# The second expert weights of a routed feed-forward layer: copied by VectorE for each tile, or read in place by TensorE at an address from a register

## The chip, the cores and the metric

One core of one Trainium2 chip. The metric is the device time of one execution in microseconds; the median of three runs stands for a kernel.

## The reference

Two blocks over x of 32 sequences of 128 tokens of 128 features: gated cross-attention and a quantised feed-forward with a convolution, then a gated patch layer and a layer of routed experts. All that matters here is the last:

```python
gate_logits = xs @ Wg                                   # 4096 tokens, 8 experts
weights, sel = jax.lax.top_k(gate_logits, TOP_K)        # TOP_K = 2
weights = jax.nn.softmax(weights)
h = relu(einsum('td,edf->etf', xs, W1) + b1)            # 128 -> 512
out_e = einsum('etf,efd->etd', h, W2) + b2              # 512 -> 128
out = sum over k of weights[t, k] * out_e[sel[t, k], t]
```

In the routed layer each token goes through two of the eight experts only, with float32 weights.

## The kernel before, in words

The kernel is one program written out by hand for five engines: every wait stands in the code, and each engine works its instructions in the order in which they stand. For each engine a function `slot` is called 16 times for each of 11 groups of four sequences (`program`). While the last sequences pass, the routed layer begins.

The rows of tokens, sorted by expert, lie in `xe_d` in DRAM. They are worked in TILES = 71 tiles of 128 rows (64 full ones and up to 7 more for the parts that don't fill). Which expert a tile has is known on the chip alone: VectorE plans it, into `tile_at`, in two parts. The first plan covers FULL = 41 tiles and is made before the tiles begin; the second is made while tiles 26 to 34 are worked (L1600 and on: `all_counts`, `all_bins` and so on, each a chain of small operations that wait for one another). SP reads the row number of a tile from `tile_at` into a register and loads its rows, up to 8 tiles ahead.

A tile i passes the engines like this:
- TensorE transposes its rows (L748), ScalarE copies the result (L1005).
- VectorE reads the expert's number into a register (`expert`, L344) and copies the first weights and bias of that expert, 128x516, from `eW1` to `w1_now`, one of four buffers (L1331, `take_weight`).
- TensorE makes the first product, four matmuls of 128x128x128 in float32 (L756); each shows as two weight loads and two products in the trace, so x8.
- ScalarE adds the bias and takes the relu (L1015, x4).
- VectorE copies the second weights, 128x512, from `eW2` to `w2_now`, one of four buffers (L1344).
- TensorE makes the second product, four matmuls (L770, x8 in the trace), whose result is summed in one bank.
- VectorE adds the expert's second bias (L1338) into `ye`, one of four buffers, and turns the rows' result numbers into integers (L1348).
- POOL scatters the result to `ye_d` (L570).

In the code each engine has a function `tile(i, j)`, which holds several tiles' steps: TensorE's is first product of tile i, transposition of tile i + 2, second product of tile i - 2; VectorE's is bias of tile i - 3, first weights of tile i + 2, second weights of tile i, row numbers of tile i - 1. Tiles 0 to 25 are worked inside the slots, two a slot (`tile_of`); from SLOT_STEPS = 26 on a plain loop calls `tile`. When tile 55 is stored, ScalarE issues six loads of results (L1125), and from tile 65 on VectorE adds the loaded results to `x_res` between the tiles (`add`, L1598). The last two groups of results are loaded when all tiles are stored (L1130), added, and stored by SP.

A wait is `wait_ge` or, where a count of zero needs none, `need` (L28). The registers that keep the last eight tiles' expert numbers belong to VectorE alone (`experts`); `expert_before` (L350) copies one of these to a fresh value for an address. A load of a register from memory with its range test shows as TENSOR_LOAD, FUSED_REGOPS and SEQ_ASSERT, the calculation of an address as FUSED_REGOPS.

Of the kernel before, what the change touches and what calls it, by code (L numbers as in the profile page):

```python
# [23 lines left out]
def need(eng, sem, count):  # L24

    if isinstance(count, int) and count <= 0:
        return
    eng.wait_ge(sem, count)  # L28
# [15 lines left out]
def build(nc, a, out):  # L44
    B, S, D = a["x"].shape
# [5 lines left out]
    E = a["L1_ffn_Wg"].shape[1]  # L51
# [8 lines left out]
    FFC = FF // 128  # L60
# [4 lines left out]
    FULL = 2 * FIRST * S // 128 - (E - 1)  # L65
# [20 lines left out]
    with ctx:  # L86
        def sb(name, shape, dtype=F32):
            return ctx.enter_context(nc.sbuf_tensor(name, shape, dtype))

        def sem(name):  # L90
            return ctx.enter_context(nc.semaphore(name))
# [105 lines left out]
        def part(n):  # L197
            taken[0] += n
            assert taken[0] <= 2 * GB * H * JN
            return flat[:, taken[0] - n:taken[0]]  # L200
# [17 lines left out]
        assert taken[0] <= half_G  # L218
        taken[0] = half_G
        hbT = part(4 * FFC * 128).rearrange("p (i c s) -> p i c s", i=4, c=FFC)  # L220
        w2_now = part(4 * FFC * D).rearrange("p (i c d) -> p i c d", i=4, c=FFC)
        ye = part(4 * D).rearrange("p (i d) -> p i d", i=4)
        wv = attnT[:, :, :, :].rearrange("p a c s -> p a (c s)")
        prep_flat = attnT[:, :, :, :].rearrange("p a c s -> p (a c s)")
# [20 lines left out]
        eW2 = sb("eW2", [128, E, FFC, D])  # L245
# [27 lines left out]
        XT_BANK, H_BANK, Y_BANK = (SC0, PT), (SC1, GC), (VO, YH)  # L273
# [11 lines left out]
        ld = {n: sem(f"loaded_{n}") for n in ld_names}  # L285
# [25 lines left out]
        m = {n: sem(n) for n in names}  # L311
# [3 lines left out]
        def valid(b, n=B):  # L315
            return not isinstance(b, int) or 0 <= b < n
# [24 lines left out]
        def expert(eng, i, j):  # L341

            at = tile_at[0:1, 1, i:i + 1] if isinstance(i, int) else tile_at[0:1, 1, bass.ds(i, 1)]
            e = eng.value_load(at, min_val=0, max_val=E - 1)  # L344
            eng.reg_mov(experts[eng.engine][j % 8], e)
            return e

        def expert_before(eng, j, lag):

            return eng.snap(experts[eng.engine][(j - lag) % 8], min_val=0, max_val=E - 1)  # L350
# [35 lines left out]
        def program(eng, slot):  # L386
# [5 lines left out]
            for g in range(-2, NG + 1):  # L392
# [1 line left out]

        counts = {e.engine: e.alloc_register(f"count_{i}") for i, e in enumerate((nc.vector, nc.gpsimd))}
        experts = {e.engine: [e.alloc_register(f"expert_{i}_{j}") for j in range(8)]
                   for i, e in enumerate((nc.vector,))}
        block = ctx.enter_context(nc.Block())


# [254 lines left out]
        def a_job(n):  # L655

            r = (n - 6) % 4
            return (n - 6) // 4, 8 * (r // 2) + r % 2
# [12 lines left out]
        def _(pe):  # L671
            for n in range(EARLY):
# [3 lines left out]
                if n < 2:  # L676
# [3 lines left out]
                    for i in range(4):  # L680
                        mm = pe.transpose(b8[:, 128 * i:128 * i + 128], wq[:, 128 * (4 * n + i):128 * (4 * n + i) + 128], ident[:, :])
                elif n < 6:
                    if n == 2:
                        pe.wait_ge(ld["wk"], 16)
                    for i in range(4):
                        h2_, c = 2 * (n - 2) + i // 2, i % 2
                        mm = pe.transpose(b8[:, 128 * i:128 * i + 128], wk[:, c, 128 * h2_:128 * h2_ + 128], ident[:, :])
                elif n < 14:
# [3 lines left out]
                    c, h0 = a_job(n)  # L692
                    r = 64 * (h0 % 2)
                    for i in range(4):
                        h = h0 + 2 * i
                        mm = pe.matmul(b8[:, 128 * i:128 * i + 128], wkT[r:r + 64, h // 2, 128 * c:128 * c + 128],
                                       wqT[r:r + 64, h // 2, :], start=True, stop=True)
                else:
                    pe.wait_ge(ld["nullk"], 32)
                    for i in range(H // 2):  # L700
                        mm = pe.matmul(b8[:, 2 * i:2 * i + 2], wqT[:, i, :], nullk[:, :], start=True, stop=True)
# [42 lines left out]
            def transpose_rows(i, j):  # L744

                pe.wait_ge(m[f"xt_in{i % 8}"], 16 * (i // 8) + 16)
                need(pe, m["xT_in"], i - 1)
                pe.transpose(XT_BANK[j % 2][:, 0:128], xt[:, i % 8, 0:D], ident[:, :]).then_inc(m["xT_out"], 1)  # L748

            def tile(i, j, n=TILES):  # L750
                if valid(i, n):
                    pe.wait_ge(m["xT_in"], i + 1)
                    pe.wait_ge(m["w1_in"], i + 1)
                    need(pe, m["hbT_in"], i - 1)
                    for c in range(FFC):
                        mm = pe.matmul(H_BANK[j % 2][:, 128 * c:128 * c + 128], w1_now[:, j % 4, 128 * c:128 * c + 128],  # L756
                                       xtT[:, j % 2, :], start=True, stop=True)
                    mm.then_inc(m["h_out"], 1)
                if valid(i + 2, n):
                    transpose_rows(i + 2, j + 2)  # L760
                if valid(i - 2, n):
                    pe.wait_ge(m["hbT_in"], i - 1)
                    pe.wait_ge(m["w2_in"], i - 1)
                    need(pe, m["ye_in"], i - 3)
                    if i == 2:
                        pe.wait_ge(m["oT_ready"], 4 * B)
                    if i == 3:
                        pe.wait_ge(m["y_taken"], B)
                    for c in range(FFC):
                        mm = pe.matmul(Y_BANK[j % 2][:, 0:D], hbT[:, (j + 2) % 4, c, :], w2_now[:, (j + 2) % 4, c, :], start=(c == 0), stop=(c == FFC - 1))  # L770
                    mm.then_inc(m["y_out"], 1)

            def first_rows():

                pe.wait_ge(m["exp_ready"], 4 * B)
                pe.wait_ge(m["pT_ready"], 4 * B)
                pe.wait_ge(m["V_ready"], V_JOBS)
                pe.wait_ge(m["tiles_known"], 1)
                transpose_rows(0, 0)
                transpose_rows(1, 1)  # L780

            def tile_of(s, i):

                n = 2 * s + i - FIRST_STEP
                if n >= 0:
                    tile(n, n % 4)

            def slot(g, k, q, b, s):
# [54 lines left out]
                if s == FIRST_STEP // 2 - 1:  # L843
                    first_rows()
# [103 lines left out]
            for i in range(SLOT_STEPS, TILES + 2):  # L948
                tile(i, i % 4)
                if i == SLOT_STEPS + 1:  # L950
                    pe.wait_ge(m["so_far_ready"], B)
                    pe.wait_ge(m["pos_taken"], B)
                    pe.matmul(POS, ones_bf[:, :], so_far[:, :], start=True, stop=True).then_inc(m["n_done"], 1)
# [180 lines left out]
        def _(dve):  # L1134
            step = chain(dve, prep_chain, 0)

            for n in A_JOBS:
                c, h0 = a_job(n)
# [89 lines left out]
            n = [0]  # L1228
# [97 lines left out]
            def take_weight(i):  # L1326

                e = expert(dve, i, i)
                need(dve, m["h_out"], i - 3)
                need(dve, m["hbT_in"], i - 3)  # L1330
                dve.tensor_copy(w1_now[:, i % 4, :], eW1[:, e, :]).then_inc(m["w1_in"], 1)  # L1331

            def tile(i, j, n=TILES):
                if valid(i - 3, n):
                    e = expert_before(dve, i, 3)
                    dve.wait_ge(m["y_out"], i - 2)
                    need(dve, m[f"ye_st{(i - 3) % 4}"], 16 * ((i - 3) // 4))
                    dve.tensor_tensor(ye[:, (j + 1) % 4, :], Y_BANK[(j + 1) % 2][:, 0:D], b2r[:, e, :], ALU.add).then_inc(m["ye_in"], 1)  # L1338
                if valid(i + 2, n):
                    take_weight(i + 2)  # L1340
                if valid(i, n):
                    e = expert_before(dve, i, 0)
                    need(dve, m["y_out"], i - 3)
                    dve.tensor_copy(w2_now[:, i % 4, :, :], eW2[:, e, :, :]).then_inc(m["w2_in"], 1)  # L1344
                if valid(i - 1, n):
                    dve.wait_ge(m["xT_out"], i)
                    need(dve, m[f"ye_st{(i - 1) % 4}"], 16 * ((i - 9) // 4 + 1))
                    dve.tensor_copy(row_out[:, (i - 1) % 8, :], xt[:, (i - 1) % 8, D:DX]).then_inc(m["out_id"], 1)  # L1348

            def tile_of(s, i):  # L1350

                n = 2 * s + i - FIRST_STEP
                if n == -1:
                    dve.wait_ge(ld["moe"], 16 * (3 + E))
                    dve.wait_ge(m["V_done"], V_JOBS)
                    dve.wait_ge(m["s_done"], 4 * B)
                    take_weight(0)
                    take_weight(1)
                if n >= 0:
                    tile(n, n % 4)  # L1360
# [291 lines left out]
```

## Time and profile before

| | |
|---|---|
| median of three runs | 861.08 us (856.96 to 863.77) |
| the profiled execution's own time | 860.79 us |
| its span, first to last instruction | 858.3 us |
| mean granted TensorE clock | 0.965 |
| TensorE busy | 779.9 us, 91% |
| VectorE busy | 623.6 us, 73% |
| ScalarE busy | 567.8 us, 66% |
| POOL busy | 427.1 us, 50% |

The profile is of one execution. PE is TensorE's matmuls, PEld its weight loads, which overlap them, DVE VectorE, ACT ScalarE; a q behind an engine's name is its sequencer or its queue of transfers. Register, wait and issue instructions are not counted as busy time. Times of a row are microseconds from the span's start unless they are called ns.

### The profile page before, as it was taken

How to read it: one execution, taken by the hardware profiler on the slowest of the kernel's cores; microseconds unless marked ns; L12 is line 12 of the kernel's file. 1: busy time of each engine (PE TensorE's matmuls, PEld its weight loads, DVE VectorE, ACT ScalarE, POOL GpSimd, SP SyncE). 2: the span in 40 equal slices, each digit the busy share in tenths (PEclk: the TensorE clock that was granted, in tenths of full speed). 3: DMA queues.
4: the chain of work that ended last, by engine and by line, in shares of the span. 5: the costliest groups of instructions: out<-in, count | busy, mean ns of one | idle time of the engine just before them, and what ended most of it. 6: DMA issues, size and time to landing. Idle time of an engine off the chain costs nothing.

```text
span 858.3 us, 22660 instructions
## 1 busy us (share of the span) xinstructions
PE 779.9 (91%) x6036; PEld 671.0 (78%) x6036; DVE 623.6 (73%) x2464; ACT 567.8 (66%) x2236; POOL 427.1 (50%) x881
## 2 busy tenths in 40 slices
PE   6899999999999999999999999998887798979982
PEld 6888888878788788888878878886665698979982
DVE  2845777877777777777777777788877676666567
ACT  4588776777777677677777767766565255646661
POOL 3022245555555455555655554555455455745542
PEclk9899999999999999999999999999798799999997
DMA  5401000000000000000000000021501011222265
GB/s 190 141 19 41 10 8 16 15 15 19 19 18 15 19 16 15 16 15 15 19 17 16 12 15 11 12 87 34 159 11 36 13 46 57 76 79 74 72 207 153
DMA packets 44324, 39.20 MB, mean 46 GB/s; under 512 B 10737, under 2 KB 38123, under 8 KB 44123
## 3 DMA queue, kind: packets, MB, share of 16 engines
q1 hardware_dynamic: 34792, 24.12, 9.9%
q0 software_dynamic: 4320, 8.89, 3.2%
q10 hardware_dynamic: 5088, 4.76, 1.7%
q8 instruction: 51, 0.84, 0.4%
q14 instruction: 73, 0.60, 0.2%
HBM read 25.69 MB, written 12.06 MB: 44 GB/s over the span
## 4 chain that ended last, share of the span: by engine, by line
PE 63%; DVE 11%; issue 9%; ACT 8%; POOL 5%; DMA 1%; DVEq 1%; ACTq 1%; POOLq 0%; SPq 0%
PE bank L740 10%; PE bank L836 7%; PE bank L741 7%; PE bank L808 7%; PE bank L742 7%; PE bank L816 5%; PE bank L756 4%; PE bank L770 4%; PE bank L942 4%; ACT probs L1050 3%; PE bank L916 1%; DVE ffn L1529 1%; ACT V L1069 1%; DVE qs L1530 1%; DVE x_res L1598 1%
## 5 line engine op out<-in xcount | busy, mean ns | idle before, releaser
L563 POOL TENSOR_SCALAR var_x<-mv_x 128x1 f32<-128x1 f32 x96 | 34.9, 364 | 264.7 <-DVE mv_x L1223 263.7
L1050 ACT ACTIVATE probs<-bank,neg_top 128x78 f32<-128x78 f32 x512 | 157.4, 322 | 5.3 <-DVE neg_top L1379 5.2
L1036 ACT ACTIVATE probsT<-bank 78x512 f32<-78x512 f32 x128 | 75.8, 592 | 118.0 <-PE bank L816 117.5
L1050 ACT ACTIVATION_READ_ACCUMULATOR probs<-bank,neg_top 128x1 f32 x512 | 104.9, 205 | 0.0
L570 POOL DMA_INDIRECT ye_d<-G,row_out x71 | 71.6, 1008 | 56.6 <-DVE G L1338 47.2
L808 PE MATMUL bank<-G,hT 128*128 128x312 f32 x256 | 94.3, 451 | 0.5 <-ACT G L1085 0.5
L1379 DVE TENSOR_REDUCE neg_top<-bank 128x4 f32<-128x312 f32 x128 | 59.9, 468 | 46.2 <-PE bank L808 44.8
L836 PE MATMUL bank<-probsT,V 78*64 78x128 f32 x1024 | 86.6, 291 | 2.9 <-ACT V L1069 2.3
L740 PE MATMUL bank<-ctxT_hi,A_lo 128*128 128x308 f32 x256 | 86.9, 340 | 1.2 <-DVE ctxT_lo L1448 1.2
L770 PE MATMUL bank<-G 128*128 128x128 f32 x568 | 77.0, 279 | 8.8 <-DVE G L1338 6.7
L816 PEld LDWEIGHTS bank<-ident,probs 128*78 128x78 f32 x512 | 58.7, 120 | 30.3 <-DVE probs L1390 2.9
L1015 ACT ACTIVATE G<-bank,w_now 128x128 f32<-128x128 f32 x284 | 80.8, 377 | 1.1 <-PE bank L756 1.1
L756 PE MATMUL bank<-xtT,w_now 128*128 128x128 f32 x568 | 78.1, 282 | 3.3 <-ACT G L1015 2.5
L816 PE MATMUL bank<-ident,probs 128*78 128x128 f32 x512 | 78.3, 276 | 1.1 <-DVE probs L1390 0.9
L742 PE MATMUL bank<-ctxT_hi,A_hi 128*128 128x308 f32 x256 | 79.0, 309 | 0.0
L770 PEld LDWEIGHTS bank<-G 128*128 128x128 f32 x568 | 69.9, 194 | 11.6 <-issue 11.6
L741 PE MATMUL bank<-ctxT_lo,A_hi 128*128 128x308 f32 x256 | 78.7, 307 | 0.0
L628 POOL DMA_INDIRECT xe_d<-xs,row_now x64 | 70.4, 1100 | 13.9 <-issue 11.0
L836 PEld LDWEIGHTS bank<-probsT,V 78*64 78x64 f32 x1024 | 55.0, 139 | 26.5 <-issue 26.2
L756 PEld LDWEIGHTS bank<-xtT,w_now 128*128 128x128 f32 x568 | 70.7, 196 | 4.7 <-issue 3.2
L1390 DVE TENSOR_TENSOR probs<-probs,rden 128x312 f32<-128x312 f32 x128 | 62.0, 485 | 4.4
L740 PE MATMUL bank<-wv_hi,ctxv_lo 128*128 128x256 f32 x192 | 64.2, 334 | 0.7 <-ACT V L1069 0.6
(266 smaller groups left out, 2185.1 us busy)
## 6 DMA issues: line engine op xcount, KB each, us to landing
xt<-xe_d SPq DMA_DIRECT2D x71, 64.5 KB, 1.8
patch<-ctx SPq DMA_DIRECT2D x34, 77.0 KB
rows<-ctx SPq DMA_DIRECT2D x30, 77.0 KB
G<-L_ffn_W SPq DMA_DIRECT2D x1, 2048.0 KB, 8.2
out<-x_res SPq DMA_DIRECT2D x8, 256.0 KB, 2.3
wv_lo<-ye_d ACTq DMA_DIRECT2D x3, 512.0 KB, 5.6
ye_d<-G,row_out POOLq DMA_INDIRECT x71, 2.3
G<-L_xattn_Wkv SPq DMA_DIRECT2D x1, 1024.0 KB, 6.0
```

What stands on the lines that cost most here:

```text
L570: pool.indirect_dma_start(ye_d, bass.IndirectOffsetOnAxis(ap=row_out[:, i % 8, :], axis=0), ye[:, i % 4, :], None)\
L740: pe.matmul(o, w_lo, x_hi, start=first, stop=False)
L741: pe.matmul(o, w_hi, x_lo, start=False, stop=False)
L742: return pe.matmul(o, w_hi, x_hi, start=False, stop=last)
L756: mm = pe.matmul(H_BANK[j % 2][:, 128 * c:128 * c + 128], w1_now[:, j % 4, 128 * c:128 * c + 128], xtT[:, j % 2, :], start=True, stop=True)
L770: mm = pe.matmul(Y_BANK[j % 2][:, 0:D], hbT[:, (j + 2) % 4, c, :], w2_now[:, (j + 2) % 4, c, :], start=(c == 0), stop=(c == FFC - 1))
L808: pe.matmul(SC[s % 2][:, 0:QH * JN], hT[:, k % 2, :], G[:, g % 2, k, QH * q:QH * q + QH, :].rearrange("p h j -> p (h j)"), start=True, sto ...
L816: mm = pe.transpose(PT[0:JN, 128 * i:128 * i + 128], probs[:, t % 3, i, :], ident[:, :])
L836: mm = pe.matmul(AT[half_of:half_of + DH, S * (i // 2):S * (i // 2) + S], V[:, vb, QH * qt + i, :], probsT[:, t % 2, i, :], start=True, st ...
L1015: ins = act.activation(hbT[:, (j + 3) % 4, c, :], H_BANK[(j + 1) % 2][:, 128 * c:128 * c + 128], ACT.Relu, bias=w1_now[:, (j + 3) % 4, FF ...
L1036: act.activation(probsT[:, t % 2, :, :].rearrange("p h s -> p (h s)"), PT[0:JN, :], ACT.Copy)\
L1050: ins = act.activation(probs[:, s % 3, i, :], SC[s % 2][:, JN * i:JN * i + JN], ACT.Exp, bias=neg_top[:, s % 2, i:i + 1], accum_out=den[:, ...
```

## The change

VectorE's copy of the second weights and its buffers `w2_now` are gone. TensorE's second product reads `eW2` itself, as the moving operand, at an address worked out from a register. For that TensorE gets eight registers of its own, reads the expert's number ahead of each tile's first product (for tile 41 behind a wait for the second plan), and takes the number of two tiles before ahead of the second product. TensorE waits once, ahead of tile 0, for the loads of the expert weights.

```diff
-        w2_now = part(4 * FFC * D).rearrange("p (i c d) -> p i c d", i=4, c=FFC)
...
         experts = {e.engine: [e.alloc_register(f"expert_{i}_{j}") for j in range(8)]
-                   for i, e in enumerate((nc.vector,))}
+                   for i, e in enumerate((nc.vector, nc.tensor))}
...
             def tile(i, j, n=TILES):
                 if valid(i, n):
+                    if i == FULL:
+                        pe.wait_ge(m["tiles_known"], 2)
+                    expert(pe, i, i)
                     pe.wait_ge(m["xT_in"], i + 1)
                     pe.wait_ge(m["w1_in"], i + 1)
                     need(pe, m["hbT_in"], i - 1)
...
                 if valid(i - 2, n):
                     pe.wait_ge(m["hbT_in"], i - 1)
-                    pe.wait_ge(m["w2_in"], i - 1)
+                    e = expert_before(pe, i, 2)
                     need(pe, m["ye_in"], i - 3)
...
                     for c in range(FFC):
-                        mm = pe.matmul(Y_BANK[j % 2][:, 0:D], hbT[:, (j + 2) % 4, c, :], w2_now[:, (j + 2) % 4, c, :], start=(c == 0), stop=(c == FFC - 1))
+                        mm = pe.matmul(Y_BANK[j % 2][:, 0:D], hbT[:, (j + 2) % 4, c, :], eW2[:, e, c, :], start=(c == 0), stop=(c == FFC - 1))
...
                 pe.wait_ge(m["tiles_known"], 1)
+                pe.wait_ge(ld["moe"], 16 * (3 + E))
                 transpose_rows(0, 0)
...
                     take_weight(i + 2)
-                if valid(i, n):
-                    e = expert_before(dve, i, 0)
-                    need(dve, m["y_out"], i - 3)
-                    dve.tensor_copy(w2_now[:, i % 4, :, :], eW2[:, e, :, :]).then_inc(m["w2_in"], 1)
```

## Rows read from the trace of the kernel before

**Rows 1.** The page: busy time (share of the span), and the chain by engine.

```profile
PE 779.9 (91%) x6036; PEld 671.0 (78%) x6036; DVE 623.6 (73%) x2464; ACT 567.8 (66%) x2236; POOL 427.1 (50%) x881
...
PE 63%; DVE 11%; issue 9%; ACT 8%; POOL 5%; DMA 1%; DVEq 1%; ACTq 1%; POOLq 0%; SPq 0%
```

**Rows 2.** Sums by stage: stretch, length, busy time of each engine, granted clock, transfers.

```profile
core 0: us, PE busy (x) PEld busy (x) DVE busy (x) ACT busy (x) POOL busy (x), PEclk, DMA share, GB/s
...
700.00:743.00 43.00, 38.04 (x326) 37.03 (x325) 26.56 (x111) 25.85 (x100) 25.37 (x31) 0.96 0.20 58
743.00:777.00 34.00, 29.24 (x239) 27.03 (x238) 22.95 (x86) 17.51 (x69) 15.29 (x16) 1.00 0.26 74
777.00:820.00 43.00, 42.87 (x383) 42.86 (x384) 26.62 (x94) 29.48 (x114) 23.74 (x24) 1.00 0.26 74
```

**Rows 3.** Timeline, dense stage: start, length, engine, line, operation.

```profile
786.10 0.29 DVE L1338 TENSOR_TENSOR G<-bank,b2r 128x128 f32<-128x128 f32 x1
...
787.40 1.14 ACT L1015 ACTIVATE G<-bank,w_now 128x128 f32<-128x128 f32 x4
...
787.69 1.06 PE L756 MATMUL bank<-xtT,w_now 128*128 128x128 f32 x8
...
788.69 1.06 PE L770 MATMUL bank<-G 128*128 128x128 f32 x8
...
789.58 1.06 PE L756 MATMUL bank<-xtT,w_now 128*128 128x128 f32 x8
```

**Rows 4.** Timeline of VectorE: a tile in the planned stage, one at the tail.

```profile
775.47 0.50 DVE L1344 COPY G<-eW 128x512 f32 x1
775.89 0.13 DVE L1348 CAST row_out<-xt 128x1 uint32<-128x1 f32 x1
...
837.73 0.42 DVE L1344 COPY G<-eW 128x512 f32 x1
838.06 0.14 DVE L1348 CAST row_out<-xt 128x1 uint32<-128x1 f32 x1
```

**Rows 5.** 743 to 777: a group of instructions, and TensorE's waits (total, times, longest).

```profile
L1344 DVE COPY G<-eW 128x512 f32 x14 | 6.8, 486 | 0.0
...
PE bank L770 <- DVE G L1338: 3.6, 5, 1.3
```

**Rows 6.** Timeline: last weights' load, second plan's end. Waits: ScalarE behind its issues.

```profile
601.48 7.20 SPq L485 DMA_DIRECT2D b2r<-L_ffn_b  x1
...
769.38 0.17 DVE L1300 TENSOR_SCALAR tile_at<-V 1x30 int32<-1x30 f32 x1
...
ACT xtT L1005 <- issue: 4.2, 1, 4.2
```

**Rows 7.** Sequencer instructions by line: ns min/median/max, first and last start.

```profile
L344 DVEq TENSOR_LOAD <-tile_at x71: 299/305/611, 669.7 to 834.1; - x71
L344 DVEq FUSED_REGOPS  x71: 183/190/216, 670.3 to 835.1; - x71
L344 DVEq SEQ_ASSERT  x71: 23/23/35, 670.5 to 835.3; - x71
...
L345 DVEq MOVE  x67: 36/36/43, 682.0 to 835.4; - x67
...
L1344 DVEq FUSED_REGOPS  x67: 57/57/57, 688.9 to 837.9; - x67
...
L493 SPq TENSOR_LOAD <-tile_at x71: 262/272/482, 653.8 to 822.6; - x71
L493 SPq FUSED_REGOPS  x71: 152/152/194, 654.4 to 822.9; - x71
...
L28 SPq EVENT_SEMAPHORE  x63: 17/17/17, 676.4 to 824.0; - x63
...
L28 PEldq EVENT_SEMAPHORE  x3: 51/51/51, 784.5 to 784.8; - x3
```

**Rows 8.** Timeline of the tail.

```profile
841.25 1.13 PE L770 MATMUL bank<-G 128*128 128x128 f32 x8 [0.52 <-DVE G L1338]
...
843.37 0.28 DVE L1338 TENSOR_TENSOR G<-bank,b2r 128x128 f32<-128x128 f32 x1
...
846.49 0.37 ACTq L1130 DMA_DIRECT2D w_out<-ye_d  x1
```

## The prediction

> **What bounds the kernel now.** I read the page's busy shares first, then its chain of waits, then the sums by stage, and last the timeline of two tiles. TensorE is busy 91% of the span and holds 63% of the chain that ended last, VectorE 11% [rows 1]. The change touches only the expert tiles (71 tiles, from about 670 us on), so the question is what bounds these. The stages [rows 2] give three answers:
> - 670 to 743 us: the tiles run between the slots of the attention program (the code puts 26 of them there, two to a slot). In the row shown, 700 to 743, TensorE is busy 38.04 of 43.00 us.
> - 743 to 777: tiles alone, with VectorE planning the rest of the tiles beside them. TensorE is busy 29.24 of 34.00 us, while VectorE, by its in-order list of short operations, sets the pace.
> - 777 to 820: TensorE is busy 42.87 of 43.00 us. The first product of a tile starts at 787.69, that of the next at 789.58 [rows 3], so a tile takes 1.90 us and VectorE waits. Nothing taken from VectorE is worth anything here. Anything put on TensorE's instruction stream counts as soon as it no longer fits in these 1.90 us.
>
> The reader is to see in these rows which engine has no idle time, since only there work added or removed changes the time.
>
> **The change, part by part.** Durations are those of the profiled execution: span 858.3 us, own time 860.79 (2.5 us lie around the span), 0.3 us under the median of 861.08. I add the sum to 860.8.
>
> *1. VectorE loses one copy of 128x512 a tile.* What it is worth is not its 0.50 us of duration but the distance from its start to that of the next operation: 775.47 to 775.89, 0.42 us; at the tail 837.73 to 838.06, 0.33 us [rows 4]. Between 743 and 777 VectorE makes 14 such copies [rows 5] (one a tile, 34.0 us / 14 = 2.4 us a tile), so at most 14 x 0.41 = 5.7 us go. TensorE's floor of 14 x 1.90 = 26.6 us allows that: 34.0 - 5.7 = 28.3. In this stage TensorE waited for VectorE's bias addition 5 times, 3.6 us [rows 5]; that is the part seen most directly, so the gain lies between 3.6 and 5.7; I take 4.5 if nothing else binds. Between 777 and 820 it is worth 0. In the 26 tiles between slots at most 26 x 0.33 = 8.6 us go, and none if VectorE's copy is never last; VectorE has 11% of the chain [rows 1], so I take 1 us. At the tail the last second product (841.25) waited for VectorE's result of two tiles before, and the last addition stands at 843.37 only because VectorE works through its list; store, gather and final additions hang on it [rows 8]. From 837 back to 830 six copies of 0.33 us are in that list, 2.0 us; the products themselves (0.9 us each) leave 1.6 us of that.
>
> *2. The wait on the copy goes, and the wait on the weights' load is new.* TensorE no longer waits for a copy; its remaining wait in that place is for the bias addition, which is the later one already [rows 5]. The new wait on the loads stands once, ahead of tile 0. The last load was issued at 601.5 us, 69 us ahead of the first tile [rows 6], and VectorE waits for the same count already: 0, and no gain either. The wait for the second plan at tile 41: VectorE ends the plan at 769.55 us [rows 6], and what has to wait for it, tile 41's first product, lies in the dense stage after 777: 0. If it were late, the load of that tile's rows by SP, which waits for the same, would be later still.
>
> *3. TensorE's stream gains register work, each tile.* It is (a) a load of the expert's number with its range test, ahead of the tile's first product; (b) a copy of the number two tiles old and, because each of the four products reads another address, four address calculations ahead of the second product. The stream is in order, so behind the load stands the whole tile: its first product, the next transposition, the second product, and with them ScalarE, VectorE and POOL. No register instruction of TensorE is in the trace, so I bound it by other engines. VectorE's same load: 305 + 190 + 23 + 36 ns, 0.55 us; SP's: 272 + 152 ns, 0.42 us and the test. VectorE's address calculation: 57 ns [rows 7]. All this runs on the sequencer while the array works off what was issued, so it is hidden as long as the sequencer's work for a tile, S, stays under 1.90 us. There is room: the first product of 789.58 waits for activations that ended at 788.54 (787.40 + 1.14), and the second product of 788.69 for a bias addition that ended at 786.39 (786.10 + 0.29), so the waits are met 0.9 to 2.3 us ahead and the stream can be issued early [rows 3].
>
> Low end of S, at VectorE's and SP's prices with 0.05 us from one to the next: three waits 0.4, load 0.5 to 0.75, addresses 0.036 + 4 x 0.057 + 5 x 0.05 = 0.5; S = 1.4 to 1.65. High end: a plain wait takes 51 ns on TensorE, against 17 on SP, and three waits in a row start within some 0.3 us (784.5 to 784.8), that is about 0.14 us apart [rows 7]: each sequencer instruction there costs some 34 ns more than elsewhere and 0.085 us until the next. Then three waits 0.41; load 0.554 + 4 x (0.034 + 0.085) = 1.03; addresses 0.264 + 5 x 0.119 = 0.86; S = 2.3. If all of it scales by three as the wait does, S is 3 or more. I take 2.2, near the sum at TensorE's own rate, because that is the only one of TensorE's own rows.
>
> Page against row, here: the Trainium skill (Advanced Engine Details and Errata, section Clock Domains) has the sequencers of SP and TensorE at the same 1.2 GHz and VectorE's at 0.96, by which TensorE's register work would cost what SP's does and S would be about 1.4. The row on the wait speaks against it, 51 ns to 17, so I do not go by it.
>
> **The sum at S = 2.2.** From 777 us on TensorE paces some 27 tiles (30 from tile 41 on, less three beside the stop of 4.2 us in which ScalarE only issues loads [rows 6]): 27 x 0.3 = +8.1. From 743 to 777 14 x 2.2 = 30.8 instead of 34.0: -3.2 (VectorE's own 28.3 is no longer the bound). Between slots the mean is 73 / 26 = 2.8 us a tile, so the sequencer has time on average, but the two tiles of a slot run close together; half of the tiles pay 0.3: 13 x 0.3 = +4 (bounds: 0 and 26 x 0.3 = 8), less 1 from VectorE. Tail: -1 (of the 1.6). Together +6.9, so 860.8 + 6.9 = 867.7 us. With S from 2.05 to 2.4 the same sum runs from 863 to 876.
>
> **Rivals.**
> *A. The cover holds (faster).* S stays under 1.90, TensorE's register work is free, and only VectorE's savings show: -1 between slots, -4.5 in the planned stretch, 0 in the dense one, -1.6 at the tail, -7.1: 853.7 us; with 5.7 in the planned stretch and 2.5 between slots, 851. For it: every measured register instruction is short, and the stream is issued ahead. Against it: TensorE's waits are three times those of SP. It decides at S = 1.90. This is the one on the other side.
> *B. The products with an address from a register are themselves issued slowly.* Now a product goes out with no visible sequencer time: between the three waits that start within 0.3 us lie a first product's 16 instructions and a transposition's two [rows 7]. If each of the 8 per tile costs one sequencer instruction of at least 51 ns, S is 2.2 + 0.4 = 2.6. Then the dense stage gives 27 x 0.7 = +19, the planned one 14 x 2.6 - 34.0 = +2.4, the slots 26 x 0.7 = 18, of which half falls into idle time, +9, the tail 0: +30, 891 us. Against it: VectorE's and SP's instructions with register addresses run in their usual durations. The Trainium skill (TensorE: Matmul & The Clock Gate, section Wait — 56ns, not 53.3ns?) says that products normally bypass the sequencer's program and cost about 62 ns each if they do not; by that, 8 x 0.062 = 0.5 us would stand where I have 0.4, and the time would be about 895 us. No run here shows it yet.
> *C. Both savings and costs are hidden*, or cancel: the time stays within 3 us of 861. That is part of the forecast's lower and A's upper spread.
>
> The clock I leave as it is: the planned stage, with its gaps, was granted the full clock, 1.00, the 2.4 GHz level [rows 2].
>
> **How the numbers follow.** Forecast (S between 1.95 and 2.45) 0.42; A 0.36; B 0.22. One percent, 8.6 us, is about what a measurement of this kernel can tell from no change. A centres on -0.8%, so it gives 0.16 to faster and 0.20 to the same; the forecast centres on +0.8% and gives 0.22 to the same and 0.20 to slower; B is slower. Together 0.16, 0.42, 0.42. The range runs from A's middle to B's: 851 to 892. The likeliest case alone has 863 to 876.
>
> **What would show each step.** In the profile after: the copy from eW is gone from VectorE, and TensorE's queue shows a load, a test and four address calculations a tile; their durations give S at once. Right: from 780 to 815 the first product's starts lie over 1.95 us apart, TensorE is busy about 86% there, with its idle time laid to issue and not to another engine. A: the starts stay 1.90 apart, and the dense stage begins 4 to 6 us earlier. B: the second product's four pairs lie further apart than the first product's, or the starts are 2.5 us apart. The step about VectorE is wrong if the planned stretch doesn't shrink although S is small. I am wrong altogether if the stages before 670 us change.

## The result, and the profile of the kernel after

The changed kernel takes 855.05 us (median of 6 runs, 853.22 to 855.73), the kernel before beside it 861.77 us (856.96 to 863.87): a ratio of 0.9926, 95% interval 0.9901 to 0.9952. It is faster by 0.7%, 6.7 us, where 0.8% slower, 867.7 us, had been forecast; rival A, the cover that holds, had 853.7. The profiled execution took 854.07 us (span 852.3) beside 860.79 (858.3) of before.

Busy time and the chain by engine, on the page after [rows 1]:

```profile
PE 774.6 (91%) x6036; PEld 667.0 (78%) x6036; DVE 598.4 (70%) x2393; ACT 568.8 (67%) x2236; POOL 426.1 (50%) x881
...
PE 64%; DVE 9%; ACT 9%; issue 8%; POOL 4%; DMA 2%; SPq 1%; ACTq 1%; DVEq 1%; POOLq 0%
```

VectorE has lost its 71 instructions (2464 to 2393) and 25.2 us of busy time, and the span is 6.0 us shorter. So about a quarter of what left VectorE reached the end.

The sums by stage after [rows 2]:

```profile
700.00:743.00 43.00, 37.98 (x338) 36.93 (x337) 22.36 (x103) 25.62 (x98) 25.76 (x32) 1.00 0.22 61
743.00:777.00 34.00, 31.76 (x278) 30.99 (x277) 19.30 (x76) 21.31 (x84) 18.37 (x19) 1.00 0.31 86
777.00:820.00 43.00, 40.23 (x361) 40.07 (x360) 17.05 (x65) 27.26 (x106) 21.76 (x22) 1.00 0.36 101
```

From 743 to 777 TensorE works 31.76 us where it worked 29.24, and issues 278 instructions of products where it issued 239: the stretch runs faster, so the dense stage begins earlier and ends ahead of 820, which is why the third row now has idle time.

In the dense stage nothing has become slower. TensorE's timeline of two dense tiles after [rows 3]:

```profile
784.57 1.06 PE L758 MATMUL bank<-xtT,w_now 128*128 128x128 f32 x8
785.46 0.27 PE L747 MATMUL bank<-ident,xt 128*128 128x128 f32 x1
785.57 1.06 PE L772 MATMUL bank<-eW,G 128*128 x8
786.46 1.06 PE L758 MATMUL bank<-xtT,w_now 128*128 128x128 f32 x8
...
787.46 1.06 PE L772 MATMUL bank<-eW,G 128*128 x8
788.36 1.06 PE L758 MATMUL bank<-xtT,w_now 128*128 128x128 f32 x8
```

First products start 1.89 and 1.90 us apart, as before, and the second product with its address from a register (L772) takes the same 1.06 us as the first (L758) and follows it without a gap.

TensorE's sequencer instructions after, by line (ns minimum, median, maximum) [rows 7], which no trace of before could show:

```profile
L343 PEldq TENSOR_LOAD <-tile_at x71: 295/301/683, 673.0 to 830.8; - x71
L343 PEldq FUSED_REGOPS  x71: 146/151/165, 673.6 to 831.3; - x71
L343 PEldq SEQ_ASSERT  x71: 18/18/28, 673.9 to 831.5; - x71
...
L344 PEldq MOVE  x71: 29/29/37, 674.0 to 831.5; - x71
...
L349 PEldq MOVE  x71: 29/29/29, 679.0 to 835.0; - x71
...
L772 PEldq FUSED_REGOPS  x284: 46/46/51, 679.1 to 835.5; - x142
...
L28 PEldq EVENT_SEMAPHORE  x1144: 51/51/669, 22.3 to 831.6; - x191
```

Beside them, from the kernel before, waits of ScalarE and VectorE (L28), and SP's address calculation and copy (L496):

```profile
L28 ACTq EVENT_SEMAPHORE  x942: 17/17/1207, 21.9 to 836.8; - x189
L28 DVEq EVENT_SEMAPHORE  x578: 21/21/50, 22.3 to 842.3; - x193
...
L496 SPq FUSED_REGOPS  x71: 37/42/48, 654.7 to 824.0; - x71
L496 SPq MOVE xt<-xe_d x71: 29/29/45, 654.8 to 824.1; - x71
```

The reader is to see that the wait is the exception: 51 ns on TensorE, where it is 17 on SP and ScalarE and 21 on VectorE. The test (151 ns) and the copy (29) take on TensorE what they take on SP (152 and 29), the load (301) lies between SP's 272 and VectorE's 305 [rows 7], and an address calculation (46) between SP's 42 and VectorE's 57. The Trainium skill (Advanced Engine Details and Errata, section Clock Domains), which the prediction had set aside, has the sequencers of SP and TensorE at 1.2 GHz and VectorE's at 0.96, a ratio of 0.8. The trace agrees for four kinds of instruction: test, assertion, copy and address calculation take 151, 18, 29 and 46 ns on TensorE and 190, 23, 36 and 57 on VectorE, 0.78 to 0.81 of it. It doesn't agree for the load (301 to 305) nor for the wait (51 to 21).

S, the sequencer's work per tile, from the starts of one dense tile after (us, read from the trace, in the order of the stream):

```
786.370 load   786.737 test   786.946 assertion   787.022 copy
787.117 wait   787.263 wait   787.389 copy
787.477 787.601 787.819 788.042 address calculations   788.265 next tile's load
```

Load and its test 0.65, copy 0.10, waits 0.15 and 0.13, copy 0.09, and four addresses of 0.124 where nothing holds them (787.477 to 787.601): S = 1.60 us. Between the end of one of these instructions and the start of the next lie 0.06 to 0.10 us. After the second address the distance is 0.22 instead of 0.12, three times, which is the array's time for two products (0.11 each): I read this as the stream standing because enough products are already issued. These 0.3 us are the room that is left: 1.60 + 0.3 = 1.90. They belong to the second product that starts at 789.36, one tile after that of 787.46 which the array has just begun, so the sequencer runs about a tile ahead.

Where the 6.0 us of the span come from is best seen from the starts of the first products (of their first weight load) of tiles 0, 26, 41, 61 and 70 (us; changed, after_again and raw_load are three executions of the changed kernel's instructions, and the last two belong to runs told of below):

```
                 start..0   0..26   26..41  41..61  61..70  70..end   span
before            675.5     68.1    36.5    37.92   19.5    21.0      858.3
changed           675.3     65.9    31.9    37.92   21.6    19.8      852.3
after_again       678.6     66.8    31.9    37.92   19.6    19.6      854.4
raw_load          675.9     64.4    32.6    37.92   19.5    19.9      850.2
```

The stage ahead of tile 0, which the change doesn't touch, varies by 3.3 us between executions of one program, and the slots by 2.4. The planned stretch (26 to 41), the dense tiles (41 to 61) and the end repeat within 0.7, and most of the answer stands there: -4.6, 0.00 and -1.2.

What comes next to the bound in the planned stretch is seen from TensorE's waits from 743 to 777 (total, times, longest) [rows 5]. A wait for a load of rows, before:

```profile
PE bank L748 <- DMA xt<-xe_d: 0.7, 1, 0.7
```

and all its waits of that stretch after:

```profile
PE bank L747 <- DMA xt<-xe_d: 1.9, 1, 1.9
PE bank L758 <- ACT G L1018: 0.3, 1, 0.3
```

The 3.6 us in which TensorE waited for VectorE's bias addition are gone. A wait of 1.9 us for tile 36's rows has grown out of one of 0.7 us.

The tail after [rows 8]:

```profile
833.59 2.84 PE L772 MATMUL bank<-eW,G 128*128 x24
...
837.38 0.28 DVE L1341 TENSOR_TENSOR G<-bank,b2r 128x128 f32<-128x128 f32 x1
...
840.55 0.37 ACTq L1133 DMA_DIRECT2D w_out<-ye_d  x1
```

Before, the last second product waited 0.52 us for VectorE; now the last three run in one piece (x24), with no wait. From the last addition to the issue of the last gathers 3.2 us pass, as before (3.1).

### The profile page after: what moved, and what is told of

It reads as the page before. It is cut to its first block, busy times and chain, and to the rows that moved or that the text cites. A ratio compares the mean times of both kernels' runs of the same rounds, so it can differ in the third digit from the quotient of the medians.

```text
span 852.3 us, 23020 instructions
## 1 busy us (share of the span) xinstructions
PE 774.6 (91%) x6036; PEld 667.0 (78%) x6036; DVE 598.4 (70%) x2393; ACT 568.8 (67%) x2236; POOL 426.1 (50%) x881
## 4 chain that ended last, share of the span: by engine, by line
PE 64%; DVE 9%; ACT 9%; issue 8%; POOL 4%; DMA 2%; SPq 1%; ACTq 1%; DVEq 1%; POOLq 0%
PE bank L739 10%; PE bank L839 7%; PE bank L811 7%; PE bank L740 7%; PE bank L741 7%; PE bank L819 5%; PE bank L758 5%; PE bank L772 5%; PE bank L945 4%; ACT probs L1053 3%; PE bank L919 1%; DVE ffn L1528 1%; DVE qs L1529 1%; ACT V L1072 1%; ACT V L1070 1%
## 5 line engine op out<-in xcount | busy, mean ns | idle before, releaser
L758 PE MATMUL bank<-xtT,w_now 128*128 128x128 f32 x568 | 76.9, 279 | 5.1 <-ACT G L1018 3.2
L772 PE MATMUL bank<-eW,G 128*128 x568 | 76.0, 278 | 3.9 <-DVE G L1341 2.1
L758 PEld LDWEIGHTS bank<-xtT,w_now 128*128 128x128 f32 x568 | 69.9, 194 | 6.8 <-issue 4.2
L772 PEld LDWEIGHTS bank<-eW,G 128*128 128x128 f32 x568 | 69.7, 194 | 4.8 <-issue 4.7
```

## The experiments

Two theories stood after the first look. T1: the gain is VectorE's copy, and TensorE's register work costs nothing as long as S is under 1.90 us. T2: both parts move the time by more than the 6 us, and the result is a balance. The kernels below tell them apart; ratios are to the kernel before on the same chip, each with its 95% interval.

**after_again: the changed kernel once more.**

> The changed kernel once more, as the partner of the three others. If the slow patch behind ScalarE's stop (a second product of 1.92 us, granted clock 0.50 between 822 and 824 us) belongs to the kernel, its profile shows it again; if it is a chance of one execution, the second products there take 1.06 us and the span is about 2 us shorter. Time 855 either way within 1.5.

854.69 us, ratio 0.9947 (0.9919 to 0.9976). It repeats: the third row of stages is above, and its interval reaches nearer to no change than the first one's. The slow patch doesn't: behind ScalarE's stop the granted clock stays at 1.00 in this execution, and the stretch of tiles 61 to 70 takes 19.6 us instead of 21.6. So the patch belongs to the execution and not to the kernel.

**copy_kept: VectorE's copy put back, read by nobody.**

```diff
+ w2_now = part(4 * FFC * D).rearrange("p (i c d) -> p i c d", i=4, c=FFC)
...
+ if valid(i, n):
+     e = expert_before(dve, i, 0)
+     need(dve, m["y_out"], i - 3)
+     dve.tensor_copy(w2_now[:, i % 4, :, :], eW2[:, e, :, :]).then_inc(m["w2_in"], 1)
```

> The changed kernel with VectorE's copy of the second weights put back; nobody reads it and nobody waits for it. TensorE's register work alone is what it has beyond the kernel before. Theory 1 (TensorE's sequencer needs 1.60 us a tile and has 1.90, so its work is free; the whole gain is VectorE's): 861 to 862 us, as before the change, and in the dense stage tiles still 1.90 us apart. Theory 2 (part of the gain comes from the wait that TensorE lost, or the register work costs something elsewhere): with the lost wait as a source the time stays below 859; with a hidden cost it goes over 864.

860.27 us, ratio 1.0005 (0.9985 to 1.0025). The whole gain is gone, though TensorE still reads the weights in place with all its register work, without the wait on the copy, and with the buffers laid out as before. The interval's upper end leaves some 2 us as the most that the register work can cost in all, so T2 is out. TensorE's waits from 743 to 777 in this kernel:

```profile
PE bank L773 <- DVE G L1342: 2.3, 5, 0.9
PE bank L748 <- DMA xt<-xe_d: 0.9, 1, 0.9
```

The waits for the bias addition are back, five of them as in [rows 5], and by stage it is the kernel before: 67.9, 36.4, 37.92, 19.4, 20.8.

**no_register: the change without TensorE's register work**, with second weights of expert i mod 8 for tile i (so the tiles' second product is computed with other weights than the reference's).

```diff
- if i == FULL:
-     pe.wait_ge(m["tiles_known"], 2)
- expert(pe, i, i)
...
- e = expert_before(pe, i, 2)
+ e = i % E
```

> The changed kernel without TensorE's register work: it reads the second weights of expert i modulo 8 at fixed addresses, so the experts' second product takes another expert's weights than the tile's; all work and all other waits are the same. Theory 1 (register work hidden everywhere): 855 us, the same as the changed kernel within 1 us. Theory 2 (it costs something between the slots, where the sequencer is often held up by waits): 851 to 853 us.

852.48 us (848.31 to 857.21), ratio 0.9904 (0.9871 to 0.9937). The median lies where the second theory had it (851 to 853), 2.2 us under after_again, but the five executions spread over 9 us and the intervals overlap. By stage it has 65.5, 32.5, 37.92, 21.8 and 19.3, the changed kernel's within their scatter, and 37.92 exactly in the dense stage. So the register work costs nothing in the dense stage; whether it costs 1 to 2 us between the slots stays open.

**second_load: the load of the number twice per tile on TensorE**, so that S passes 1.90.

```diff
  expert(pe, i, i)
+ expert(pe, i, i)
```

> The changed kernel with the expert's number read twice per tile by TensorE. From the trace after, a load with its range test takes 0.75 us of the sequencer, so its work a tile goes from 1.60 to 2.35 us. Theory 1 (hidden up to 1.90 us, then paid in full): tiles in the dense stage 2.35 us apart, some 27 x 0.45 = 12 us there and 1 to 6 between the slots and in the planned stage, together 868 to 873 us. Theory 2 (the order of the stream gives more slack than that, a queue that bridges several tiles): 855 us.

872.55 us, ratio 1.0159 (1.0127 to 1.0191). TensorE's timeline of dense tiles in this kernel:

```profile
785.09 1.13 PE L759 MATMUL bank<-xtT,w_now 128*128 128x128 f32 x8
786.05 0.27 PE L747 MATMUL bank<-ident,xt 128*128 128x128 f32 x1
786.16 1.06 PE L773 MATMUL bank<-eW,G 128*128 x8
787.46 1.13 PE L759 MATMUL bank<-xtT,w_now 128*128 128x128 f32 x8 [0.24 <-issue]
```

The median lies within the 868 to 873 expected. First products are 2.30 us apart on average (45.97 / 20), a little under the 2.35 expected: the trace shows two loads and two tests a tile but one copy, so the work added is 0.65 us and S is 1.60 + 0.65 = 2.25. The idle time ahead of the first product is laid to issue, the mark that the prediction named for a sequencer that paces the array. By stage the kernel has 72.0, 35.1, 45.97, 22.1 and 19.4: the slots pay 5 to 8 us, the planned stretch 3.

**load_tested: the load moved instead of kept**, S between the two.

```diff
- expert(pe, i, i)
+ pe.value_load(tile_at[0:1, 1, i:i + 1], min_val=0, max_val=E - 1)
...
- e = expert_before(pe, i, 2)
+ e = pe.value_load(tile_at[0:1, 1, i - 2:i - 1], min_val=0, max_val=E - 1)
```

> The changed kernel, with the number not kept in a register between a tile's first and second product: TensorE reads it ahead of the first (that value is used nowhere) and again, with its range test, ahead of the second. Two loads of 0.65 us from start to start with their tests, two waits (0.27) and four addresses (0.50) are 2.06 us of sequencer work per tile, between the 1.60 of the changed kernel and the 2.25 to 2.29 of second_load. Theory (the work is hidden up to 1.90 us and counts one for one above): 2.04 to 2.08 us between dense tiles, 41.2 us for the 20 of them in place of 37.92, and 858 to 861 in all. Rival (a knee elsewhere: work that stands in the middle of the tile, behind the wait for hbT, is less hidden than the same ahead of it): 2.15 us or more apart; or the same 1.90 if it is better hidden.

862.03 us, ratio 1.0021 (0.9999 to 1.0043), 1 us above the expected 858 to 861. The 20 dense tiles take 42.44 us, 2.12 apart, over the 2.04 to 2.08 expected and under the rival's 2.15. The sequencer's loads ahead of the second product start at 785.282 and 787.395, 2.11 apart with no instruction held up in between; in second_load the period is 2.29 and the tiles are 2.30 apart. So above 1.90 the tile takes what the sequencer takes, and its sums from single instructions come within 0.06 us of it: 2.06 for 2.12 here, 2.25 for 2.30 in second_load, one for one within that error. The 0.05 us missing in my sum stand between the assertion and the first calculation, 0.15 us in the tile shown and not 0.08. Its timeline:

```profile
785.14 1.13 PE L758 MATMUL bank<-xtT,w_now 128*128 128x128 f32 x8
...
787.25 1.13 PE L758 MATMUL bank<-xtT,w_now 128*128 128x128 f32 x8
```

The planned stretch takes 33.0 us, 0.4 to 1.1 more than the changed kernel's three executions, and the slots 66.8, at the upper end of their 64.4 to 66.8: what these pay at S = 2.1 is within the scatter or little above it.

**raw_load: a load without its test beside the one that is there.**

```diff
+ pe.value_load(tile_at[0:1, 1, i:i + 1])
  expert(pe, i, i)
```

> The changed kernel, with one more load of the number into a register of TensorE for each tile, without the test of its range and without the addresses: 0.30 us by its duration and about 0.06 between two instructions. Theory (the sequencer's work per tile is 1.60 us and hidden up to the 1.90 us between two dense tiles, one for one above): 1.96 us of work, so the 20 dense tiles come 1.90 to 1.97 us apart (37.9 to 39.4 us for all, from 37.92) and the time is 855 to 858. Rival (the queue of issued products doesn't carry the sequencer's work over a whole tile, so that already in the changed kernel each tenth of a microsecond more costs): 2.1 us or more apart, 860 or more.

854.11 us, ratio 0.9934 (0.9915 to 0.9953). This tells nothing of the theory: the load, whose value is used nowhere, isn't in the compiled program (TensorE's queue has 71 loads, as the changed kernel's), so it is the changed kernel's stream once more. In second_load the range test kept the load alive. The nearest point below the threshold is therefore S = 1.60 itself; where between 1.60 and 2.06 the cover ends is argued from the 0.3 us of room, not tried.

**copy_planned, copy_slots, copy_late: the unused copy back for a part of the tiles**, to see where it is paid. The edit is that of copy_kept, with a narrower condition:

```diff
+ if SLOT_STEPS <= i < FULL:      (copy_planned: tiles 26 to 40)
+ if 0 <= i < SLOT_STEPS:         (copy_slots: tiles 0 to 25)
+ if FULL <= i < n:               (copy_late: tiles 41 to 70)
```

> The changed kernel, with VectorE's copy of second weights back (unused by TensorE) for tiles 26 to 40 alone, 15 copies of 0.4 us with their sequencer work. Theory (VectorE ended that stretch; the copy's removal was worth 4.57 us there): the stretch goes back from 31.9 to 36.4 us, within 0.3, and the time to 859 to 860. Rival (the 4.57 us came from the copies of the slots, whose backlog was carried into the planned stretch): it stays under 33 us, time about 855.

857.23 us, ratio 0.9954 (0.9937 to 0.9971); the planned stretch takes 35.7 us. Those 15 copies cost 3.8 us of the 4.57 there, 0.26 each: the theory's cause, 0.7 us short of its size. The total is 2 us under the theory's.

> The changed kernel, with the copy back for tiles 0 to 25 alone (the slots). Theory: the slots grow by 1 to 2 us (65.9 to about 67.5), the planned stretch stays at 31.9 to 32.5 us; time 856 to 857. Rival (backlog carried on): the planned stretch grows by over 2 us too, time about 859.

856.58 us, ratio 0.9954 (0.9931 to 0.9976). The median is within the expected 856 to 857. In the profiled execution the slots take 65.4 us, no more than without the copies, and the planned stretch 33.2, 1.3 more, over the 32.5 expected and under the rival's 2 us more. But this execution took 851.32 us, the fastest of the ten and 5 us under their median, and began tile 0 at 671.1 us, 4 us earlier than any of the changed kernel. Where these 26 copies are paid, in the slots or behind them, isn't settled by it.

> The changed kernel, with the copy back for tiles 41 to 70 alone (dense stage and end). Theory: the 20 dense tiles stay 1.896 us apart, since TensorE is never short there; from tile 70 to the end 1.0 to 1.6 us more; the stretch of tiles 61 to 70 between 19.4 and 21.8 us; time about 856. Rival (VectorE is needed in the dense stage as well): 1.93 us or more apart there, time 857 or more.

853.86 us, ratio 0.9924 (0.9891 to 0.9957). The dense tiles take 37.92 us with and without the copy; from tile 70 to the end it is 21.2 instead of 19.8. Time put on VectorE in the dense stage is free, and 1.4 us at the end is what the copy cost there. In the median, 2 us under the expected 856, that doesn't show.

By stage the three parts come to 3.8 + 1.3 + 1.4 = 6.5 us, near the 5.6 to 6 of the whole copy. By their medians, each against the kernel before on its chip, they come to about 2 of copy_kept's 5.6. The intervals are 3 to 6 us wide, so the medians don't contradict the stages, but they don't confirm them either; the division by stage rests on one profiled execution of each kernel.

**pads_spread: SyncE's eight pads two by two ahead of tiles 36 to 39.** The wait of tile 36's transposition was new, and I took it for what now bounds the planned stretch.

```diff
- if i == FULL - 5:
-     pad_experts(sp)
+ if FULL - 5 <= i < FULL - 1:
+     pad_experts(sp, 2 * (i - FULL + 5), 2)
```

> The changed kernel, with SyncE's eight stores of each expert's last rows (the pads, 8.8 us in one stretch ahead of the loads of tile 36) spread two by two ahead of the loads of tiles 36 to 39. Theory (with VectorE's copy gone, the planned stretch has become quick enough to meet SyncE's pads, and the transposition of tile 36 waits 1.9 to 2.1 us for its rows): that wait goes, and the 15 tiles of the planned stretch take about 30 us in place of 31.9; time 852 to 854. Rival (the wait only stands in the place of another, since VectorE or ScalarE is behind in that stretch anyway): the stretch stays at 31.9 us within 0.3, time about 855.

853.04 us, ratio 0.9921 (0.9903 to 0.9939), and 32.0 us for the planned stretch, as before the edit: the rival holds there, though the median itself fell in the theory's range (852 to 854) and not at the rival's 855. TensorE's waits from 743 to 777 in it:

```profile
PE bank L772 <- DVE G L1341: 1.2, 2, 0.7
PE bank L758 <- DVE w_now L1334: 0.3, 1, 0.3
PE bank L758 <- issue: 0.2, 1, 0.2
```

The transfer's wait is gone, and VectorE's are in its place, 1.5 us of them. I read this so: VectorE had used the 1.9 us in which TensorE stood to catch up with its own list. The trace shows the exchange of the waits; that reason for it is argued.

**issues_spread: ScalarE's six early loads of results one per tile.** In every kernel so far the stretch of tiles 61 to 70 takes 19.4 us or more, where nine dense tiles would take 17.1. In the changed kernel ScalarE stands there for its issues; its wait from 810 to 830 (total, times, longest):

```profile
ACT xtT L1008 <- issue: 4.6, 1, 4.6
```

and the sums of two stretches behind it, whose third column from the end is the granted clock:

```profile
820.00:822.00 2.00, 2.00 (x15) 2.00 (x14) 0.28 (x2) 1.66 (x8) 0.00 (x0) 0.68 1.09 378
822.00:824.00 2.00, 2.00 (x11) 2.00 (x11) 0.45 (x2) 0.43 (x2) 0.49 (x1) 0.50 1.09 381
```

TensorE idles 2.8 us for want of ScalarE's rectification, and after it the granted clock is at 0.50, the 1.2 GHz level, from about 821 to 824: 11 instructions of products in 2 us instead of 20. That is how this execution lost 2.1 us more here than the one of the kernel before, which had an idle time of 2.3 us in that place and the full clock: 0.5 by the longer idle time, the rest at the lower clock. The six issues themselves, on ScalarE's sequencer in the changed kernel:

```profile
813.09 0.42 ACTq L1128 DMA_DIRECT2D wv_lo<-ye_d  x1
...
813.54 0.72 ACTq L1128 DMA_DIRECT2D wv_lo<-ye_d  x1
814.28 1.09 ACTq L1128 DMA_DIRECT2D attnT<-ye_d  x2
815.40 1.11 ACTq L1128 DMA_DIRECT2D ffn<-ye_d  x1
816.54 1.63 ACTq L1128 DMA_DIRECT2D ctxT_hi<-ye_d  x1
```

They grow longer towards the end: the first takes 0.42 us, the last 1.63.

```diff
- if i == OLD + 7:
+ if OLD + 7 <= i < OLD + 7 + EARLY_GROUPS:
...
-     for t in range(EARLY_GROUPS):
+     for t in (i - OLD - 7,):
```

> The changed kernel, with ScalarE's six early loads of results issued one in each of the iterations of tiles 62 to 67 in place of all six in that of tile 62. Theory (the stretch of tiles 61 to 70 takes 19.6 to 21.8 us in place of 17.1, which nine dense tiles of 1.896 us would take, because ScalarE issues the six gathers in one stretch and its rectification comes late): the stretch falls to 17.1 to 18 us, time 851 to 853, and no stretch with a granted clock below 1.0 there. Rival (the issues cost ScalarE the same wherever they stand, and the loads come later for the end): the stretch falls, but the time from tile 70 to the end grows by as much, time about 855.

851.36 us, ratio 0.9893 (0.9875 to 0.9910). The stretch takes 16.95 us and the end 19.7, so nothing is given back. The same two stretches in this kernel:

```profile
820.00:822.00 2.00, 2.00 (x20) 2.00 (x19) 0.84 (x4) 1.41 (x7) 1.06 (x2) 1.00 1.03 348
822.00:824.00 2.00, 2.00 (x20) 2.00 (x19) 1.95 (x8) 1.41 (x7) 0.53 (x2) 1.00 1.07 355
```

and ScalarE's timeline there, one issue between two parts of a tile's work:

```profile
818.16 0.36 ACT L1018 ACTIVATE G<-bank,w_now 128x128 f32<-128x128 f32 x1
818.32 0.37 ACTq L1128 DMA_DIRECT2D attnT<-ye_d  x1
818.41 0.88 ACT L1018 ACTIVATE G<-bank,w_now 128x128 f32<-128x128 f32 x3
```

The first two and the last of the six issues of this kernel (nanoseconds, minimum, median, maximum):

```profile
L1128 ACTq DMA_DIRECT2D wv_lo<-ye_d x2: 378/394/410, 815.0 to 816.4; - x2
...
L1128 ACTq DMA_DIRECT2D ctxT_hi<-ye_d x1: 366/366/366, 824.0 to 824.0; - x1
```

So an issue of 0.4 us fits into what ScalarE has free in each tile, and spreading also makes the issues themselves cheaper: the six take 2.3 us of its sequencer apart and 4.9 in one piece.

**both_spread: the two edits together.**

> Both of these edits together, the pads and the early loads of results spread. If both theories hold, the gains add: planned stretch about 30 us, tiles 61 to 70 about 17.5, time 849 to 851. If neither does, about 855, as the changed kernel.

848.99 us (848.85 to 849.72), at the lower end of the 849 to 851 of both theories together, ratio 0.9874 (0.9855 to 0.9892), the fastest of all. By stage the planned stretch (32.1) shows nothing of the pads; that this kernel is 2.4 us under issues_spread lies in stages that vary by as much between executions, and the two intervals overlap. The gain that is shown is that of the issues.

## Why the prediction was wrong

**The failed step is part 3, the value of S.** It took 2.2, "near the sum at TensorE's own rate", where the trace shows 1.60, and with 1.90 as the point from which it decides, this turned +8.1 in the dense stage into 0, +4 between the slots into 0 to 2, and the planned stretch's -3.2 into -4.6. The reason given, TensorE's wait of 51 ns against SP's 17, was a true row, but it was carried over to instructions of another kind: the terms 0.41, 1.03 and 0.86 measured 0.27, 0.75 and 0.58. Two of three waits are separate instructions; the load takes 301 ns, as VectorE's does. The low end, 1.4 to 1.65, held S. It was formed from VectorE's and SP's prices for the same instructions, three rows for the operations themselves, and should have outweighed one row for another operation. The clocks that the prediction cites from the Trainium skill (Advanced Engine Details and Errata, section Clock Domains) pointed the same way, to an S of about 1.4.

**One range was added up wrongly.** "With S from 2.05 to 2.4 the same sum runs from 863 to 876" doesn't come out of that sum: its three terms with S change by 27 + 14 + 13 = 54 us for each microsecond of S, which gives some 860 to 878. In the same way rival B at an S of 2.7 gives about 897, not 895, and the first of the two waits in the dense stage was met 1.0 us ahead (789.58 - 788.54), not 0.9. None of these decided the outcome.

**The threshold and its slope were right.** Below 1.90 nothing is paid (37.92 us with S = 1.60 and with no register work at all); above it each 0.1 us of S is 0.1 us per dense tile (S of 2.06 and 2.25 by their sums, tiles 2.12 and 2.30 us apart). At the predicted S of 2.2 the dense stage would have paid 0.3 per tile as forecast: load_tested and second_load, 2.12 and 2.30, stand on either side, at ratios of 1.0021 and 1.0159 to the kernel before. A line between them gives 1.008 at 2.2, the 0.8% that was forecast (worked out, not run).

**Part 1, VectorE's savings.** The planned stretch: 4.5 forecast, 4.57 measured; 4.5 was picked between 3.6 and 5.7, so that it agrees to a tenth is luck. The dense stage: 0 and 0.00. The tail: 1.6 under rival A, 1.2 (1.4 by copy_late). Between the slots: 1 forecast; 2.2 in the profiled pair, 1.3 in after_again, 3.7 in raw_load, while one program's own executions differ by 2.4 there: a saving, whose size isn't settled. Its reason for the planned stretch, the bias addition that TensorE waits for, holds: the waits go with the copy and come back with it.

**Part 2, the waits.** 0, and nothing in the trace speaks against it: the first tile starts within the scatter of the stage before.

**Rival A** has all its parts: -1, -4.5, 0, -1.6 against -2.2, -4.6, 0, -1.2, and 853.7 against 855.05. It did not have the 2.1 us lost behind ScalarE's stop, which come and go with the clock there, and that its total is so near is in part luck: 0.9 us more saved, 2.1 lost. It had been held less likely than the forecast for the 51 ns alone.

**Rival B** is false: products with an address from a register take 275 ns each, as those of the first product and as before, and their four pairs follow one another without a gap. Both lines of the changed kernel:

```profile
L772 PE MATMUL bank<-eW,G x568: 275/275/421, 681.0 to 836.2; 128*128 x190
...
L758 PE MATMUL bank<-xtT,w_now x568: 273/275/421, 675.3 to 833.5; 128*128 128x128 f32 x190
```

The rule of the Trainium skill cited with it (TensorE: Matmul & The Clock Gate, section Wait — 56ns, not 53.3ns?), that a product which doesn't bypass the sequencer's program costs about 62 ns, finds no such product here; all that the sequencer shows for each of the four products of a tile is the address calculation, 46 ns.

**Rival C**, a time within 3 us of 861, needs a ratio of 0.9965 or more. The changed kernel's first interval (to 0.9952) and raw_load's (to 0.9953) exclude it; after_again's (to 0.9976) alone does not.

## What to carry to other kernels

An operand copied only because its address is dynamic can be read in place, if the register work per tile fits under the array's time per tile; count it in instructions of the sequencer (here 1.60 us for one load with its test, two copies, two waits and four addresses, under 1.90). Price each kind by the same kind on another engine; another kind on the same engine misled here. The cover has a sharp end: one more load (0.65 us) turned a gain of 0.7% into a loss of 1.6%. Issues of transfers on an engine that the chain needs were best spread one per tile.

## What the runs showed of the hardware that was not expected

- TensorE's wait is the exception among its sequencer instructions: 51 ns to SP's 17, where test (151 to 152), copy (29 to 29), address calculation (46 to 42) and load (301 to 272) are close.
- The sequencer runs about a tile ahead of the array in the dense stage (the calculations at 787.477 and 787.601 for the product that starts at 789.36; by my estimate 34 weight loads and products, a tile's number), and is then held between address calculations at 0.22 us a step instead of 0.12. So 1.60 us of register work with two waits left no gap.
- An idle time of TensorE behind ScalarE's stop is followed by the 1.2 GHz level in some executions and not in others, and its length doesn't tell them apart: after 2.8 and 3.0 us (changed, no_register), after 2.4 (copy_planned) and 3.4 (copy_slots) the granted clock fell to 0.50; after 2.2 (copy_kept, copy_late), 2.3 (before, raw_load), 2.4 (after_again) and 3.1 (pads_spread) it stayed at 1.00. What decides is open. With the issues spread there is no such idle time, and no fall.
- Six issues of gathers in one piece on ScalarE's sequencer take 0.42, 0.72, 0.53, 0.53, 1.11 and 1.63 us; one per tile, each takes 0.37 to 0.41.
- A removed wait may be a rest that another engine used: the pads' 1.9 us went, and VectorE's 1.5 us came.
